# Issuing the loads of x and ctx from ScalarE's program instead of SyncE's, in a routed cross-attention and expert kernel

**Trace summary.** One profiled execution on the slowest core, in us unless ns is written; L12 is line 12 of the kernel. 1 busy time (PEld: TensorE's weight loads), 2 busy tenths in 40 slices (PEclk: granted clock), 3 DMA queues, 4 the chain that ended last, 5 costly groups with the idle time before them and its releaser, 6 DMA issues.

```text
span 801.0 us, 20985 instructions
## 1 busy us (share of the span) xinstructions
PE 696.3 (87%) x4340; PEld 475.3 (59%) x4341; DVE 571.6 (71%) x2182; ACT 600.1 (75%) x1198; POOL 433.8 (54%) x507
## 2 busy tenths in 40 slices
PE   6858555799989899899989998999898989599996
PEld 5848545566756666566657665667575745255553
DVE  3646465587968687788867986887687868388862
ACT  4958443789877879698968896988687867488882
POOL 2004244465656555665757575747575657646632
PEclk9877765799999999899999998999899999799998
DMA  8956527184837384756565656665655433334321
GB/s 306 343 173 206 210 67 250 42 273 148 294 104 276 121 271 146 237 183 213 202 215 204 220 206 210 197 223 184 215 204 170 146 106 108 113 108 136 104 76 37
DMA packets 84019, 145.09 MB, mean 181 GB/s; under 512 B 30325, under 2 KB 30325, under 8 KB 83842
## 3 DMA queue, kind: packets, MB, share of 16 engines
q1 hardware_dynamic: 58194, 77.26, 29.2%
q0 software_dynamic: 25776, 67.27, 25.0%
HBM read 111.84 MB, written 36.59 MB: 185 GB/s over the span
## 4 chain that ended last, share of the span: by engine, by line
PE 38%; issue 19%; DMA 17%; DVE 11%; POOL 7%; SPq 4%; DVEq 1%; ACT 1%; POOLq 0%; ACTq 0%
PE ps_mm L812 23%; DMA queue<-payload,entry 10%; POOL queue L488 5%; DMA meta<-queue 5%; PE ps_scores L748 4%; PE ps_lnT L709 4%; SPq L418 3%; PE ps_xT L736 2%; DVE oh L1143 2%; DVE res L1177 2%; DMA x_in<-in_x 2%; PE ps_bcast L726 2%; DVE x L1155 2%; POOL out L503 1%; PE ps_rows L791 1%
## 5 line engine op out<-in xcount | busy, mean ns | idle before, releaser
L496 POOL DMA_INDIRECT x_got<-in_x,meta x136 | 140.8, 1035 | 153.5 <-DMA meta<-queue 106.8
L812 PE MATMUL ps_mm<-w_hi,hiT 128*128 x540 | 212.0, 393 | 0.0
L812 PE MATMUL ps_mm<-w_lo,hiT 128*128 x540 | 211.9, 392 | 0.0
L812 PE MATMUL ps_mm<-w_hi,loT 128*128 x540 | 211.0, 391 | 0.0
L503 POOL DMA_INDIRECT out<-res,ids_out x135 | 135.8, 1006 | 74.7 <-DVE res L1177 35.4
L748 PEld LDWEIGHTS ps_scores<-gates,xT 128*128 128x128 f32 x1024 | 145.9, 211 | 16.4 <-ACT xT L597 4.0
L488 POOL DMA_INDIRECT queue<-payload,entry x128 | 130.5, 1019 | 39.2 <-issue 35.6
L748 PE MATMUL ps_scores<-gates,xT 128*128 128x10 f32 (+1 forms) x1024 | 139.4, 273 | 3.6 <-DVE enc_now L932 2.0
L1177 DVE SCALAR_TENSOR_TENSOR res<-ps_mm,pick_scale,base 128x512 f32<-128x512 f32 x135 | 101.2, 750 | 47.2 <-PE ps_mm L812 40.9
L624 ACT ACTIVATE hiT<-ps_lnT 128x512 f16<-128x512 f32 x135 | 80.3, 595 | 65.7 <-PE ps_lnT L709 64.5
L1155 DVE SCALAR_TENSOR_TENSOR x<-x_got,meta,ps_bcast 128x512 f32<-128x512 f32 x136 | 101.0, 742 | 16.8 <-PE ps_bcast L726 14.0
(11 more groups left out here) (151 smaller groups left out, 829.5 us busy)
## 6 DMA issues: line engine op xcount, KB each, us to landing
x_in<-in_x SPq DMA_DIRECT2D x32, 1024.0 KB, 7.3
c_in<-in_ctx SPq DMA_DIRECT2D x32, 1024.0 KB
x<-in_L_ffn_expert_w SPq DMA_DIRECT2D x4, 1024.0 KB, 13.0
meta<-queue SPq DMA_DIRECT2D x136, 1.0 KB
x_got<-in_x,meta POOLq DMA_INDIRECT x136, 5.0
out<-res,ids_out POOLq DMA_INDIRECT x135
base<-in_L_ffn_expert_w SPq DMA_DIRECT2D x2, 1024.0 KB, 11.5
res<-in_L_ffn_expert_w SPq DMA_DIRECT2D x2, 1024.0 KB, 14.2
```

The costliest lines, as they stand in the source:

```text
L496: pool.indirect_dma_start(x_got[:, j, :], None, x_rows, bass.IndirectOffsetOnAxis(ap=meta[:, j, 0:1].bitcast(U32), axis=0), bounds_check=N ...
L812: last = nc.tensor.matmul(ps_mm[:, j % 2, :], lhs[:, j % 2, xs], w[:, bass.ds(e, 1), at].rearrange("p a h -> p (a h)"), start=(k == 0), st ...
```

**Timings so far.**

| | us |
|---|---|
| median of three runs | 802.17 |
| lowest and highest | 801.49, 802.68 |
| span of the profiled execution | 801.0 |
| PE (TensorE) busy | 696.3 (87%) |
| ACT busy | 600.1 (75%) |
| DVE busy | 571.6 (71%) |
| POOL busy | 433.8 (54%) |
| first-half load of x issued, first of ten steps in a row | 211.12 |
| first-half load of x issued, last of these ten | 585.79 |

**Computes.**

```python
def _L0_xattn_ref(decoder_states, encoder_states, step, mlp_weight, mlp_bias):
    w = mlp_weight[0]
    w_enc, w_dec = (w[:DIM], w[DIM:])
    enc_proj = encoder_states @ w_enc
    dec_proj = decoder_states @ w_dec
    return dec_proj[:, :, None] + enc_proj[:, None, :] + mlp_bias[0]

def _L0_ffn_ref(x, gate_w, expert_w):
    scores = jnp.einsum('bsh,eh->bse', x, gate_w)
    chosen = jnp.argmax(scores, axis=-1)
    onehot = jax.nn.one_hot(chosen, gate_w.shape[0], dtype=x.dtype)
    expert_out = jnp.einsum('bsh,efh->bsef', x, expert_w)
    return x + jnp.einsum('bsef,bse->bsf', expert_out, onehot)

x = x + _L0_xattn_ref(_layernorm(x, axis=-1), ctx_1024, 0, L0_xattn_mlp_weight, L0_xattn_mlp_bias)
x = x + _L0_ffn_ref(_layernorm(x, axis=-1), L0_ffn_gate_w, L0_ffn_expert_w)
```

**Change tried.** From the second step on the two loads of each half (x and ctx) are taken out of SP's program and issued from ACT's, on ACT's DMA queue. The waits ahead of them are the same. The second half for step t is issued behind the square of tile 0 of step t, the first half for step t + 1 behind the square of tile 4 of step t. SP keeps the loads of the first step, the weights and the reads of `meta`.

```diff
@@ SP's program
-            def load_half(s, h):
-
-                if later(s):
-
-                    alone(x_T, tile_no(s - 1, 4 * h + 4))
-                    alone(x_squared, tile_no(s - 1, 4 * h + 4))
-                    alone(ctx_dotted, tile_no(s - 1, 4 * h + 4))
-                src = 2 * s + h
-                load_one(x_in, x, x_loaded, src, h)
-                load_one(c_in, ctx, c_loaded, src, h)
-
...
             def step(t):
-                s, g = t, t - 2
+                g = t - 2
                 first = t if isinstance(t, int) else None
                 if first == 1:
                     load_weights(5)
-                if on(s + 1, NS):
-                    load_half(s + 1, 0)
...
                         read_meta(g, j, places[j])
-                if on(s + 1, NS):
-                    load_half(s + 1, 1)
                 if first == 1:
                     load_weights(7)
@@ ACT's program
+            def load_half(s, h):
+                act.wait_ge(x_T, tile_no(s - 1, 4 * h + 4))
+                act.wait_ge(x_squared, tile_no(s - 1, 4 * h + 4))
+                act.wait_ge(ctx_dotted, tile_no(s - 1, 4 * h + 4))
+                for dst, dram, arrived in ((x_in, x, x_loaded), (c_in, ctx, c_loaded)):
+                    act.dma_start(dst[:, 4 * h:4 * h + 4, :],
+                                  dram[bass.ds(2 * s + h, 1), :, :].rearrange("a (j p) h -> p (a j) h", p=P))\
+                       .then_inc(arrived[h], 16)
 
             def step(t):
                 for i in range(TS):
...
                         square_x(t, i)
                     for e in experts_at(t, i, 3):
                         weights_sum(e)
+                    if i == 0 and later(t) and on(t, NS):
+                        load_half(t, 1)
+                    if i == 4 and on(t + 1, NS):
+                        load_half(t + 1, 0)
```

**Effect.** The kernel now needs 6.6% more time.

The kernel after took 858.14 us in the median (852.0 to 867.95), the kernel before 801.83 us beside it: ratio 1.066, 95% interval 1.061 to 1.071. The ratio leaves out the run of 867.95 us, which was in a slower state. The change makes the kernel 6.6% slower. The profiled execution has a span of 849.1 us against 801.0 us.

The account below looks back on a forecast made before the run. It took two loops sharing a 41.6 us step as the bound, PE waiting for one-hot tiles and POOL for `meta`. 802 - 28 (late reads) + 11 (ACT's issuing) gave about 785 us, range 768 to 806.

Parts of the forecast that it names:

- the strongest way to the other side: Second-half loads start beside the first `meta` reads, delaying PE's one-hot wait: about 816 us; slower by over 0.2%, chance 0.24.
- The late reads of `meta`: POOL's late gather waits for reads behind 2 MB of loads; that wait goes, 2 us a step, 28 us.
- ACT's own time: Issuing two pairs adds about 2 us to ACT's step, partly absorbed at the one-hot wait; charged 0.8 us a step, 11 us.

Follow-up runs that it names:

- both halves moved: Kernel after with first-half loads at the end of ACT's slot 3, second-half loads behind the ohT copy in slot 1: 776.2 us, ratio 0.975 to the kernel before.

**Why the prediction was wrong.**

The prediction was 785 us, 2% faster; the kernel took 858.14 us, 6.6% slower (interval 6.1% to 7.1%). The cause is not that ACT issues the loads, but when they now start: the change moved both halves to times at which they run over the small transfers that each step waits for. A step grew from 41.5 to 45.3 us. Each step sends token numbers to a queue in HBM and reads them back (`meta`), and PE waits for one-hot tiles made from the first four reads. PE's wait for these rose from 47.1 us to 95.2 us, by 48.1 us, and the profiled span by 48.1 us too (to the tenth that is chance, as smaller waits rose and fell beside it).

- **The second-half loads: the step that failed.** The prediction named a delay of the first reads by these loads as the strongest way to the other side, with 816 us, but its sum held no term for it, without a reason for leaving it at nothing; 816 us was also too little. SP's program had kept these loads 4.6 us behind the first read of `meta`, by its order alone. On ACT they start at the end of its slot 0, 1.1 us behind that read on average, and in one step the fourth read took 6.61 us instead of 1.69 us. From the first read to PE's one-hot matmuls it is 8.6 us a step instead of 5.2 us. With the second-half loads issued one slot later, behind a copy that can only follow these reads, the ratio to the kernel before fell from 1.066 to 1.011, and PE's wait to 47.7 us. The reverse trial, with all loads on SP but the second half ahead of the reads, took 860.74 us against 796.71 us (ratio 1.080); most of that is the slower reads (9.1 us instead of 5.2 us a step), the rest (1.2 us a step) comes ahead of them, where SP's reads now also stood behind the loads' own waits.
- **The first-half loads: missed altogether.** The prediction said nothing of these loads, which the change also moved, by about one slot. They are issued at the end of ACT's slot 4, so the last queue write follows them by 9.1 us instead of 15.1 us, and the leg from that write to the first read of `meta` grew from 6.0 to 8.8 us a step. With only these loads issued one slot earlier the leg was 5.9 us and the ratio 1.006. A late first read also comes nearer to the second-half loads, which start by ACT's slots (1.1 us ahead of them on average, and 2.6 us once the leg was short again). That is why either move alone wins back most of the loss: ratios of 1.011 and 1.006 from 1.066, gains that do not add up.
- **The late reads of `meta`: right about the wait, open as to its worth.** The prediction took 28 us off for the last two reads of `meta`, 2 us a step. The last two reads of a group no longer wait behind 2 MB of loads on their queue. The seventh gather's wait of 2.3 us on average fell to the 0.3 us between any two issues, the 2 us a step that were forecast, in the slower kernel too. That the time falls by as much was not shown. With both halves moved back out of the way the kernel took 776.2 us against 796.71 us, ratio 0.975 (0.969 to 0.981), and a step 39.0 us (from the first read at 231.05 to that at 582.33, nine steps) against 41.5 us (233.07 to 606.65). Of these 2.5 us a step, 1.5 us are PE's wait for the one-hot tiles (1.0 us instead of 2.5 us). About 1.1 us, an estimate, is PE's clock: with so few waits left, PE worked at the lower of its two clock levels for 9.1 us instead of 29.8 us between 225 and 620 us. The prediction had no term for that. How much of the gain goes back to the late reads was not measured by itself; a shorter leg from the last queue write to the first read (5.5 for 6.0 us) is in it too.
- **ACT's own time: charged with 11 us, of which no trace shows a sign.** The issue of a pair stretched the slot that was looked at by about 0.4 us, in front of a wait of 8.68 us. PE's waits for ACT, summed over the span, did not grow: 18.1 us before, 11.3 us after, 17.6 us with both halves moved. The kernel with both halves moved issues all the loads from ACT and is 2.5% faster than the kernel before, so no cost of ACT stands behind the slowdown. What ACT pays in that kernel was not isolated beyond this.

A second queue gave the reads no shelter. The Trainium skill, "DMA: Bandwidth & Descriptors", section "Issuing engines are not separate DMA queues", states that DMAs started by SP, ACT or POOL run on the same 16 DMA engines and interleave there. The traces agree with that: a 1 KB read on SP's queue took 6.61 us in a step with ACT's loads in flight and 1.69 us in one without, and 5.35 us behind loads on the same queue.

**What to carry to other kernels.**

Before a large load is moved to another engine's program, write down when it starts in the step and what small transfers are in flight then; the order of one program may be the only thing that keeps the two apart. Place bulk loads by the end of the latency-bound round trip (here, behind the instruction that uses its result), not by the slot in which their buffer comes free. A gain on one wait can be lost where another leg of the same loop grows: read all legs of the loop, from write to read-back to use.

**What the runs showed of the hardware.**

A separate queue did not protect short transfers. Reads of 1 KB, issued within about 2 us of 2 MB of loads from the other queue, landed late: PE's one-hot matmuls, which need four of them, started 7.3 to 11.3 us behind the first read (eleven steps of two kernels). Where the loads followed 2.5 us or more behind the first read and PE waited for the tiles, it was 5.1 to 5.4 us. Loads begun 9 instead of 15 us ahead of the last of the queue writes (which share POOL's queue with the scatters of `out`) lengthened the time until the read-back could start from about 6 to about 9 us. By which of those transfers the writes were held up, the loads themselves or scatters that the loads had held up, stays open.

In the kernel before PE's clock fell to its lower level (0.5 granted, 1.2 GHz) 1 us after a wait of 3.31 us had ended, and 3.4 us of matmuls ran at half the rate (0.43 us apart instead of 0.21 us). In the kernel after, with a wait of 8.80 us, the level was low from 427.66 to 437.90, of which 4.1 us were work and the rest waiting. So in these two steps the longer wait cost PE hardly more slow work than the shorter one. Between 225 and 620 us the kernel before had seven such low stretches, the kernel with both halves moved two.
